# Expert-merged FFN weights of a fused two-layer kernel: fp32 products in four 27-row tiles instead of split fp32r products in 128-row tiles, with extra products while the gate is worked out

## The edit

The products are taken in plain fp32. Weight rows lie in DRAM in a new order (`merge_rows`, built on the host from the same inputs as an input of the kernel): three weight rows with their nine expert parts give 27 rows, and four such tiles lie at partitions 0, 32, 64 and 96. The moving side is a block-diagonal gate matrix of 27 rows by 96 columns in each tile. TensorE runs four tiles one behind the other into four banks, 20 matmuls a set and 18 sets (the last shorter), and ScalarE and VectorE copy two banks each of up to 480 columns. The merged weights lie in SBUF with the sample as the innermost index, so that staging copies read with a stride of 32 elements. The copies of the first weights of samples 0 and 1 are made by GpSimd after nine sets. Four products of 376 columns that nobody reads go into bank 7 while the gate is worked out. Loads are one transfer per set, with five buffers.

```diff
-FW = F + 5
+NJ = 3
+KM = NJ * (E + 1)
+ROWS = 2 * F
+NM = -(-ROWS // (4 * NJ))
+SETS = -(-NM // 5)
+W1_SETS = -(-F // (20 * NJ))
...
-        w1m = take(B * FW).rearrange("p (b f) -> p b f", b=B)
-        w2m = take(B * F).rearrange("p (b f) -> p b f", b=B)
-
-        tvc = sb("tvc", [P, 2, 1024], scope=early)
+        wm = take(NM * 4 * NJ * B).rearrange("p (n i a) -> p i n a", i=4, a=NJ * B)
+        wrow = arena[:, 0:NM * 4 * NJ * B].rearrange("p (f b) -> p f b", b=B)
+
+        tvc = sb("tvc", [P, 5, 5 * P], scope=early)
         tvb = sb("tvb", [E + 1, F + D], scope=early)
         g9 = sb("g9", [E + 1, B + 1], scope=early)
-        gblk = sb("gblk", [P, 8, B], scope=early)
-        gcol = sb("gcol", [72, B], scope=early)
+        gblk = sb("gblk", [P, NJ * B], scope=early)
+        bmb = sb("bmb", [P, B, 5], scope=early)
+        gcol = sb("gcol", [P, B], scope=early)
         ghm = sb("ghm", [P, B], scope=early)
 
-        merging = ctx.enter_context(ExitStack())
-        mg_high = sb("mg_high", [P, 4, 256], F32R, scope=merging)
-        mg_low = sb("mg_low", [P, 4, 256], F32R, scope=merging)
-        gb_high = sb("gb_high", [P, 8 * B], F32R, scope=merging)
-        gb_low = sb("gb_low", [P, 8 * B], F32R, scope=merging)
-        merging.close()
...
-        def merged_dst(w, c, s):
-
-            if w == 0:
-                return w1m[:, :, 0:F].rearrange("p b (j g) -> p g j b", j=8)[:, bass.ds(c * 8 + 2 * s, 2)]
-            v = w2m[:, :, :].rearrange("p b (k j g) -> p g k j b", k=4, j=8)
-            return v[:, bass.ds(c * 2 + s // 2, 1), 2 * (s % 2):2 * (s % 2) + 2].rearrange("p a k j b -> p (a k) j b")
+        def merged_out(s, i):
+
+            n = min(5, NM - 5 * s)
+            return wm[:, i, 5 * s:5 * s + n, :], bank[4 * (s % 2) + i][:, 0:n * NJ * B].rearrange("p (c a) -> p c a", c=n)
+
+        def merged_for(w, b):
+
+            return wrow[:, w * F:(w + 1) * F, bass.ds(b, 1)].rearrange("p f b -> p (f b)")
...
-            return w1m[:, bass.ds(b, 1), F + k]
+            return bmb[:, bass.ds(b, 1), k]
...
-            sp.wait_ge(S("tvc_zero"), 2)
-
-
-            for w, (tv, base) in enumerate((("tv_W1", "W1"), ("tv_W2", "W2"))):
-                tvr = ffn[tv].rearrange("e (j g) c -> (e j) (g c)", j=8)
-                bsr = ffn[base].rearrange("(j g) c -> j (g c)", j=8)
-
-                def load(n, r):
-
-                    for half in range(2):
-                        if not (is_known(n) and n == 0):
-
-                            sp.wait_ge(S("mg_low"), n * 8 + (4 * r + 2 * half - 6))
-                        at, cols = (n * 2 + (r - 8 * w)) * 1024 + 512 * half, slice(512 * half, 512 * half + 512)
-                        sp.dma_start(tvc[0:64, r, cols], tvr[:, bass.ds(at, 512)]).then_inc(S(f"tv_in{r}{half}"), 16)
-                        sp.dma_start(tvc[64:72, r, cols], bsr[:, bass.ds(at, 512)]).then_inc(S(f"tv_in{r}{half}"), 16)
-                if w == 0:
-                    load(0, 0)
-                    load(0, 1)
-                with sp.Fori(1 if w == 0 else 4, 4 if w == 0 else 8) as n:
-                    for r in range(2):
-                        load(n, r)
+
+            def load(n, r):
+
+                if not (is_known(n) and n == 0):
+                    sp.wait_ge(S("mg_mm"), n * 5 + (r - 4))
+                sp.dma_start(tvc[:, r, :], mrows[:, bass.ds((n * 5 + r) * 5 * P, 5 * P)]).then_inc(S(f"tv_in{r}"), 16)
+            for r in range(5):
+                load(0, r)
+            with sp.Fori(1, SETS // 5) as n:
+                for r in range(5):
+                    load(n, r)
+            for r in range(SETS % 5):
+                load(SETS // 5, r)
...
-            with pool.Fori(0, 8) as n:
-                for r in range(2):
-                    for s in range(4):
-                        pool.wait_ge(S("mg_high"), n * 8 + (4 * r + s + 1))
-                        pool.tensor_tensor(mg_low[:, s, :], tvc[:, r, s * 256:(s + 1) * 256],
-                                           mg_high[:, s, :].bitcast(F32), ALU.subtract).then_inc(S("mg_low"), 1)
-            pool.wait_ge(S("mg_act"), 32)
-            pool.wait_ge(S("mg_dve"), 32)
+            pool.wait_ge(S("mg_act"), W1_SETS)
+            pool.wait_ge(S("mg_dve"), W1_SETS)
+            for t in range(2):
+                pool.tensor_copy(wst[:, t, 0:F], merged_for(0, t)).then_inc(S("f_w1_first"), 1)
+            pool.wait_ge(S("mg_act"), SETS)
+            pool.wait_ge(S("mg_dve"), SETS)
 
             def stage_w(t, r):
                 reuse(pool, S("f_y"), t, 2)
-                pool.tensor_copy(wst[:, r, F:2 * F], w2m[:, bass.ds(t, 1), :].rearrange("p a f -> p (a f)")).then_inc(S("f_w2"), 1)
+                pool.tensor_copy(wst[:, r, F:2 * F], merged_for(1, t)).then_inc(S("f_w2"), 1)
...
+            def keep_running(n):
+                pe.matmul(bank[7][:, 0:n], C("centre"), chunk(xn, 0, n), start=True, stop=True, skip_group_check=True)
+            for k in range(2):
+                keep_running(CH)
             pe.wait_ge(S("gh_sum"), B // 2)
             pe.matmul(bank[4][0:E, 0:B], W("gfc2")[:, 0:E], ghm[:, :], start=True, stop=True).then_inc(S("g_mm"), 1)
+            keep_running(CH)
             pe.wait_ge(S("g9_ready"), 2)
-            pe.matmul(bank[5][0:72, 0:B], C("rep", E + 1), g9[:, 0:B], start=True, stop=True).then_inc(S("grep_mm"), 1)
+            pe.matmul(bank[5][:, 0:B], C("rep", E + 1), g9[:, 0:B], start=True, stop=True).then_inc(S("grep_mm"), 1)
             pe.wait_ge(S("tvb_in"), 64)
             for k in range(5):
                 mm = pe.matmul(bank[6][:, k * B:(k + 1) * B], tvb[:, k * P:(k + 1) * P], g9[:, 0:B], start=True, stop=True, skip_group_check=True)
             mm.then_inc(S("bm_mm"), 1)
+            keep_running(CH)
             pe.wait_ge(S("gblk_ready"), 1)
 
-
-            def merge(n, r):
-                for s in range(4):
-                    pe.wait_ge(S("mg_low"), n * 8 + (4 * r + s + 1))
-                    if not (is_known(n) and n == 0):
-
-                        pe.wait_ge(S("mg_act" if s % 2 == 0 else "mg_dve"), n * 4 + (2 * r + s // 2 - 3))
-                    for k in range(2):
-                        dst, at = bank[4 * r + s][:, k * 256:(k + 1) * 256], slice(k * P, (k + 1) * P)
-                        pe.matmul(dst, mg_high[:, s, at], gb_high[:, :], start=True, stop=False, skip_group_check=True)
-                        pe.matmul(dst, mg_high[:, s, at], gb_low[:, :], start=False, stop=False, skip_group_check=True)
-                        mm = pe.matmul(dst, mg_low[:, s, at], gb_high[:, :], start=False, stop=True, skip_group_check=True)
-                    mm.then_inc(S("mg_mm"), 1)
-            pe.wait_ge(S("bm_copied"), 1)
-            for r in range(2):
-                merge(0, r)
-            with pe.Fori(1, 8) as n:
-                for r in range(2):
-                    merge(n, r)
-            pe.wait_ge(S("mg_act"), 32)
-            pe.wait_ge(S("mg_dve"), 32)
+            def merge(n, r, h):
+                pe.wait_ge(S(f"tv_in{r}"), n * 16 + 16)
+                for c in range(min(5, NM - 5 * (5 * n + r))):
+                    for i in range(4):
+                        mm = pe.matmul(bank[4 * h + i][:, c * NJ * B:(c + 1) * NJ * B], tvc[32 * i:32 * i + KM, r, c * P:(c + 1) * P],
+                                       gblk[32 * i:32 * i + KM, :], start=True, stop=True, skip_group_check=True)
+                mm.then_inc(S("mg_mm"), 1)
+            for s in range(SETS):
+                if s == 1:
+                    pe.wait_ge(S("bm_copied"), 1)
+                if s >= 2:
+                    pe.wait_ge(S("mg_act"), s - 1)
+                    pe.wait_ge(S("mg_dve"), s - 1)
+                merge(s // 5, s % 5, s % 2)
+            pe.wait_ge(S("mg_act"), SETS)
+            pe.wait_ge(S("mg_dve"), SETS)
 
             def ffn_step(t, r):
                 if live(t, 0, B):
-                    pe.wait_ge(S("f_w1"), t + 1)
+                    if is_known(t) and t < 2:
...
+                        pe.wait_ge(S("f_w1_first"), t + 1)
+                    else:
+                        pe.wait_ge(S("f_w1"), t - 1)
...
-                with act.Fori(4 * w, 4 * w + 4) as n:
-                    for r in range(2):
-                        for s in (0, 2):
-                            act.wait_ge(S("mg_mm"), n * 8 + (4 * r + s + 1))
-                            act.copy(merged_dst(w, n * 2 + (r - 8 * w), s),
-                                     bank[4 * r + s].rearrange("p (g j b) -> p g j b", g=2, j=8)).then_inc(S("mg_act"), 1)
+            for s in range(SETS):
+                act.wait_ge(S("mg_mm"), s + 1)
+                for i in range(2):
+                    ins = act.copy(*merged_out(s, i))
+                ins.then_inc(S("mg_act"), 1)
             act.wait_ge(S("bm_copied"), 1)
-            act.wait_ge(S("mg_act"), 32)
-            act.wait_ge(S("mg_dve"), 32)
+            act.wait_ge(S("mg_act"), SETS)
```

(98 more changed lines are left out.)

## The computation

```python
gh = relu(x @ gfc1_w.T + gfc1_b)
g = (gh @ gfc2_w.T + gfc2_b).mean(axis=1)
W1m = W1 + einsum('be,efd->bfd', g, tv_W1)
b1m = b1 + g @ tv_b1
W2m = W2 + einsum('be,edf->bdf', g, tv_W2)
b2m = b2 + g @ tv_b2
h = relu(einsum('bsd,bfd->bsf', x, W1m) + b1m[:, None, :])
out = einsum('bsf,bdf->bsd', h, W2m) + b2m[:, None, :]
res = x + out     # then a layer norm
```

## Where the time went without the edit

| | before |
|---|---|
| median of 3 runs | 796.43 us |
| the profiled execution, its own time | 798.29 us |
| its span in the profile | 796.5 us |
| TensorE matmuls busy | 668.2 us (84%) |
| TensorE weight loads busy | 566.1 us (71%) |
| VectorE busy | 560.9 us (70%) |
| ScalarE busy | 452.1 us (57%) |
| GpSimd busy | 357.4 us (45%) |

### One profiled run, no edit

How to read it: one execution, slowest core, us unless ns; L and a number is a source line. 1 busy time by engine, 2 the same in 40 slices (tenths; PEclk the granted TensorE clock), 3 DMA queues, 4 the chain that set the end, 5 groups by cost and what they waited for, 6 DMA issues and landing times.

```text
span 796.5 us, 17687 instructions
## 1 busy us (share of the span) xinstructions
PE 668.2 (84%) x5411; PEld 566.1 (71%) x5411; DVE 560.9 (70%) x1466; ACT 452.1 (57%) x1192; POOL 357.4 (45%) x568
## 2 busy tenths in 40 slices
PE   3968998989999995789999998883698999999900
PEld 2435897678889962478888887772587988888800
DVE  4763664589945559538889889786678788888714
ACT  5528442946756563767777766660365666666600
POOL 0220000058823325322224558858977067777742
PEclk9969999989999997959999999998789999999965
DMA  7200000013200059995000000000013378888637
GB/s 226 53 15 15 2 2 1 1 45 90 75 0 0 0 160 352 358 355 168 2 2 3 2 22 29 22 22 31 17 52 129 108 269 282 287 288 284 221 119 267
DMA packets 63421, 87.07 MB, mean 109 GB/s; under 512 B 8609, under 2 KB 48318, under 8 KB 63103
## 3 DMA queue, kind: packets, MB, share of 16 engines
q1 hardware_dynamic: 53791, 73.39, 28.2%
q0 software_dynamic: 5344, 10.80, 4.3%
q10 hardware_dynamic: 4224, 2.10, 0.9%
HBM read 24.70 MB, written 37.19 MB: 78 GB/s over the span
## 4 chain that ended last, share of the span: by engine, by line
PE 45%; DVE 18%; issue 14%; ACT 12%; POOL 6%; DMA 3%; SPq 1%; DVEq 0%; ACTq 0%; POOLq 0%
DVE h_f L1978 4%; PE ps L1105 3%; PE ps3b L1145 3%; POOL rows_by_expert L796 3%; PE ps L1040 2%; ACT h_s L1441 2%; PE ps3a L1132 2%; PE ps3a L1040 2%; PE ps3b L1050 2%; PE ps3a L1050 2%; DVE hT L676 2%; ACT h_hi L1444 2%; PE ps3a L1173 1%; DVE x_lo L1963 1%; PE ps3b L1135 1%
## 5 line engine op out<-in xcount | busy, mean ns | idle before, releaser
L826 POOL DMA_INDIRECT rows_by_token<-yrow,homei x93 | 99.1, 1066 | 51.2 <-issue 27.4
L1444 ACT CAST h_hi<-h_f 128x384 fp32r<-128x384 f32 x86 | 44.3, 515 | 74.8 <-DVE h_f L1978 69.3
L708 POOL TENSOR_TENSOR mg_low<-tvc,mg_high 128x256 fp32r<-128x256 f32 x64 | 46.2, 742 | 55.5 <-DVE mg_high L1609 55.5
L1393 ACT ACTIVATE arena<-ps3a,arena 128x141 f32<-128x141 f32 x192 | 56.0, 391 | 8.3 <-DVE arena L1862 7.9
L2001 DVE TENSOR_TENSOR h_lo<-h_f,h_hi 128x384 fp32r<-128x384 f32 x86 | 48.0, 558 | 16.5 <-ACT h_hi L1444 15.1
L1838 DVE RECIPROCAL arena<-ps 128x141 f32<-128x141 f32 x32 | 33.3, 1041 | 19.1 <-PE ps L1108 19.1
L1862 DVE TENSOR_REDUCE arena<-ps3a 128x2 f32<-128x282 f32 x96 | 38.5, 442 | 9.5 <-PE ps3a L1132 9.4
L1375 ACT ACTIVATE arena<-ps,vec,cst 128x141 f32<-128x141 f32 x32 | 15.2, 474 | 50.8 <-PE ps L1123 46.1
L796 POOL DMA_INDIRECT rows_by_expert<-xr,m_at x36 | 35.8, 994 | 11.0 <-issue 11.0
L715 POOL COPY wst<-arena 128x512 f32 (+1 forms) x32 | 19.6, 613 | 44.9 <-PE ps3a L1050 22.9
L760 POOL COPY arena<-arena 128x104 f32<-128x104 f32 x32 | 8.7, 272 | 63.7 <-ACT arena L1395 63.7
(11 more groups left out here) (438 smaller groups left out, 2504.5 us busy)
## 6 DMA issues: line engine op xcount, KB each, us to landing
rows_by_expert<-zeros SPq DMA_DIRECT2D x1, 18915.0 KB, 59.5
wb<-wparts SPq DMA_DIRECT2D x31, 512.0 KB, 3.1
wb<-wparts SPq DMA_DIRECT2D x31, 256.0 KB, 3.0
xrow<-rows_by_expert SPq DMA_DIRECT2D x31, 195.0 KB
rows_by_token<-zeros SPq DMA_DIRECT2D x2, 2304.0 KB, 43.0
tvc<-in_L_ffn_tv_W_dram SPq DMA_DIRECT2D x32, 128.0 KB
ysum<-rows_by_token SPq DMA_DIRECT2D x10, 320.0 KB, 5.9
arena<-in_x_dram SPq DMA_DIRECT2D x2, 1024.0 KB, 7.8
```

The lines of the kernel that those rows point to most:

```text
L708: pool.tensor_tensor(mg_low[:, s, :], tvc[:, r, s * 256:(s + 1) * 256], mg_high[:, s, :].bitcast(F32), ALU.subtract).then_inc(S("mg_low"), 1)
L826: pool.indirect_dma_start(yt[:, :], bass.IndirectOffsetOnAxis(ap=homei[:, q, s:s + 1], axis=0), yrow[:, q, s, :], None, oob_is_err=True).t ...
L1393: ins = act.activation(b_e[:, q, h, :], bank[2 + i][:, (h % 2) * N:(h % 2) * N + N], ACT.Exp, bias=b_nm[:, q, h:h + 1])
L1444: act.copy(h_hi[:, s, 0:n], h_f[:, s, 0:n]).then_inc(S("h_hi"), 1)
```

## On the chip

The edit saved 3.7% of the run time.

The changed kernel took 766.13 us (median of 10 runs, 760.02 to 771.23) against 796.3 us before (10 runs, 792.27 to 798.81): a ratio of 0.9628, 95% interval 0.9594 to 0.9661, or 30 us less. The forecast was 764 us. (The ratio is worked out over all runs of a kernel and not from the two medians.)

What follows compares the result with a forecast made beforehand. The old merge was taken as TensorE-bound, the new one as bound by evictions from PSUM, the FFN still by TensorE. Minus 30 in the merge and minus 1 on each border gave 796.4 - 32 = 764 us, range 757 to 776.

Steps and rivals of the forecast that it cites:

- minus 30 in the merge of the expert weights: Merge of the expert weights: falls from 54.7 to about 25 us, minus 30.
- minus 1 on each border: Ahead of the merge: about 2 us go, perhaps 1 returns. Behind it: the 1.9 us before the FFN shrink. Minus 1 each.
- What bounded the old merge: Old merge: bound by TensorE's three matmuls per piece, 64 pieces at about 0.86 us, with VectorE full as well.
- the copies out of PSUM: New merge: two 480-column copies each on ScalarE and VectorE bound it, 0.65 us a copy, 1.3 a set, 24 in all.
- the sum's minus 31: Merge and the step into the FFN: minus 30 for the merge, minus 1 behind it, with no halved clock counted.
- a halved clock in the sparser merge: New merge: a possible halved clock, named with smaller FFN stretches as a few us each, not in the sum.
- The extra products: Border ahead of the merge: products into bank 7 stand in front of waiting matmuls and return perhaps 1 us of the gain.
- The time of a group of four products: New merge: 86 groups of four 27-row matmuls at 96 columns take 0.16 to 0.24 us each, 14 to 21 in all.
- The gate: Border ahead of the merge: gate casts, first split and GpSimd subtraction go, about 2 us, less perhaps 1: minus 1.
- Weight copies with a stride of 32 elements: FFN: strided reads might take 1.15 us a copy; ScalarE then needs 1.7 us of the 1.89 us period, TensorE still bounds.

## Afterwards

### Why the forecast held, and which term missed

The forecast was 764 us, minus 32, as a sum of minus 30 in the merge of the expert weights and minus 1 on each border. Measured were 766.1 us against 796.3 us, ratio 0.9628 (0.9594 to 0.9661).

**The main cause is that four 27-row products run at once in TensorE's array, which lets TensorE take plain fp32 products and spares the other engines the split.** From the first product of the merge to the first FFN product ("merge and step") the old kernel took 56.6 us (its first 5.4 us at half clock) and the new one 32.5 us, in one profile each. With the same new products issued tile by tile, so that neighbours use the same rows of the array, the kernel took 836.4 us instead of 766.1 us, and a record (one of the two that a product shows in the trace) took 0.138 us at half clock instead of 0.053 us. Without overlap the simpler fp32 product would have brought nothing: at the full clock its 688 records, at the measured 0.078 us each, need an estimated 54 us. The Trainium skill says of weight loads (TensorE: Matmul & The Clock Gate, The mechanism, What overlaps and what doesn't) that they overlap running products only where the row group differs. The trace agrees for different row groups, with four records per 0.11 us in alternation and one per 0.11 us within a single tile. It doesn't bear out the "only": in the old merge a weight load of 0.19 us began at 178.02 us on all 128 rows, between records on the same rows at 178.01 and 178.13 us.

**What bounded the old merge was misread.** The forecast called it bound by TensorE's three products a piece, with VectorE full as well. The trace has six full-height products a piece, 384 records in all. At the full clock they start 0.12 us apart, which makes 46 us, but between 172 and 220 us their mean spacing was 0.137 us: after about every twelfth TensorE waited for GpSimd's low part, which waited for VectorE, and VectorE was busy 47.95 of 48 us with casts and scattered copies. The busy share of TensorE hides these waits.

```profile
178.36 0.74 POOL L708 TENSOR_TENSOR mg_low<-tvc,mg_high 128x256 fp32r<-128x256 f32 x1 [0.23 <-DVE mg_high L1609]
...
178.97 0.28 PE L1023 MATMUL ps3b<-gb_high,mg_low 128*128 128x256 f32 x1
...
179.16 0.39 PE L1021 MATMUL ps3b<-gb_high,mg_high 128*128 128x256 f32 x1
```

So by these rows VectorE set the pace: two pieces, or twelve records, took 1.64 us, of which TensorE alone would have needed 1.44 us. The sum didn't suffer, as the new kernel relieves both. But faster products alone, with the split and the scattered copies kept, would have gained little by these rows; no run tried it.

**In the new merge at the full clock the copies out of PSUM are the longest term, as forecast, but no engine is full.** Two 480-column copies took VectorE 1.22 us (1.3 us was said). A set of 20 products took 1.37 us on average, since VectorE waits 0.40 us for TensorE in every second set; the sum had no such term. That makes 24.7 us for 18 sets where 24 us was said: two small misses, 0.08 us too much for the copies and 0.15 us missing for the hand-over, cancel in part, which is luck. The Trainium skill names the copy as what may bound after packing (TensorEngine Tiling (Array Packing), PSUM Bottleneck), and the trace agrees as far as the copies are 1.22 of 1.37 us. When the clock stayed up, in the run with 128 instead of 96 moving columns in each product, merge and step took 26.5 us, 30.1 us less than before: close to the sum's minus 31 for the clock it assumed.

**The term that missed is the clock.** The forecast named a halved clock in the sparser merge as worth a few microseconds and put it at zero in the sum. In the profile of the changed kernel the clock was 0.50, the 1.2 GHz level, from 175.9 us to 199.8 us, 4.0 us into the FFN. A set then took 2.13 us and TensorE bound again, which made merge and step 6.0 us longer than the 26.5 us. Over twelve executions the time goes with the mean granted clock, from 760.0 us at 0.933 over 765 to 767 us at 0.921 to 0.922 to 773.7 us at 0.909. How much of that each of them lost in the merge isn't known, as one alone was profiled, and the mean doesn't tell: the profiled run with 128 columns had 0.918 over its whole span and 1.00 through the merge.

**The extra products were misjudged.** The forecast gave the four products that nobody reads, issued while the gate is worked out, only a cost, 1 us of delay. They did delay the merge, by 1.5 us, but returned 12 us in all: without them the changed kernel took 778.0 us, ratio 0.9783 (0.9741 to 0.9826). They fill the pauses before the merge (TensorE busy 8.00 of 8 us instead of 5.39 of 7 us). Without them the clock fell at 164.8 us, 0.7 us into the merge, and stayed at half until 205.7 us, past its end. Yet they are worth this only beside packed products of 96 columns. Added to the old kernel they changed nothing measurable (0.9992, 0.9961 to 1.0023); there the clock came back by itself within 7 us. Beside packed products of 128 columns they are not needed either: 760.3 us without (ratio 0.9577), 763.1 us with (0.9570), with intervals that overlap. So of the 30 us, some 18 come from the new products with their clock down, and 12 from the products that nobody reads.

**The time of a group of four products was right, its reason not quite.** 0.16 to 0.24 us was said, from moving columns; measured were about 0.22 us (two records, 0.112 us each) at the full and 0.427 us at half clock. 128 moving columns took the same. Bringing in 128 weight columns is what fits: two passes over them are 256 cycles, 0.107 us at 2.4 GHz and 0.213 us at 1.2 GHz. That there are two passes in a record is inferred from these two spacings; no run varied the weight columns. By the Trainium skill (TensorE: Matmul & The Clock Gate, LDWEIGHTS (loading the stationary operand)) a weight load's time goes with its columns and not its rows. The trace agrees, with a median of 187 ns for 27 rows and 187 to 192 ns for 128 rows, both of 128 columns.

**The borders and the FFN.** The gate gained 0.6 us for 1 us said. From the start of the last two copies to the first FFN product it was 1.9 us before and 0.5 us after, where the last set is a short one. Weight copies with a stride of 32 elements took 1.14 us instead of 0.62 us, as said (1.15 us), and stayed hidden: the FFN kept its 127 records in 15 us.

What stays open: why the clock came back under packed products of 128 columns (in the one profile where it had fallen) and not under 96; why it fell with 128 columns when the tiles came in turn; and what tipped it at 176 us in the profiled run, after a pause of 0.6 us in TensorE. No run varied rows, columns and pauses apart. The two runs without extra products also differ in when the clock fell, 0.7 us after the first product of the merge at 96 columns and 1.0 us before it at 128.

### What to carry to other kernels

Products of few rows are cheap only if neighbours lie in different row groups of the array: alternate the tiles, and then size the stage by the copies out of PSUM. When such packed products replace dense ones, look at the granted clock in the new stage before reading its durations: a stretch at half clock here was worth more than the borders that the sum dealt with, and cheap ways out in these runs were filling the pauses ahead of it, or widening the moving side up to the weight columns, which cost no time. And where two engines of the old stage are both near full, read the spacing of the records and not the busy shares to see which of them waits.

### What the runs showed of the hardware

- TensorE can be busy without a pause and keep half clock: 35 us of packed 27-row products with 96 moving columns at 0.50. With 128 columns the clock was back after some 7 us, as under full-height products; but with the same 128 columns issued tile by tile it stayed at 0.50 while TensorE was busy for 86 of 86 us.
- Packed fp32 products of 128 weight columns take the same time with 96 and with 128 moving columns, 0.11 us for four records at the full clock.
- A copy of 512 fp32 columns within SBUF on ScalarE takes 0.62 us with consecutive reads and 1.14 us with reads 128 bytes apart; on GpSimd 0.61 us and 1.13 us.
